# A graph network's node table built inside the dense stage, with its stores issued by SP

## The diff under test

The 98 pieces of T0 are built in `dense`. SP loads node rows straight into the 64 feature columns of 14 row buffers (14 pieces in its step 0, ten in each later step), and one step later issues their stores. GpSimd clears the last four columns once and copies the node types in, waits for all stores, and then scatters seven columns per step, from the 12th step on. 44 instead of 48 destination groups are gathered in `dense`. The four calls of `exact_thirds`, which stood between VectorE's row copies, now stand one after the other in `tables`.

```diff
-EARLY = 48
+EARLY = 44
...
-                sp.dma_start(types[:, :], node_type).then_inc(types_in, 16)
-
-                def body(st):
-                    if st.on():
-                        wait(sp, copied, st.n - (UT - 1), e.sp_passed)
-                        sp.dma_start(xin[st.s][:, :, :], node_rows(e.x, st.n * GN)).then_inc(x_in[st.s], 16)
-                run_groups(sp, body, UT, 0)
+                sp.dma_start(e.ntypes[:, :], node_type).then_inc(types_in, 16)
+                wait(sp, types_in, 16, e.sp_passed)
...
-                        act.wait_ge(copied, st.n + 1)
-                        act.wait_ge(typed, st.n + 1)
-                        act.dma_start(node_rows(e.T0, st.n * GN), row[st.s][:, :, :]).then_inc(row_out[st.s], 16)
...
-                        v.wait_ge(x_in[st.s], 16 * (st.k + 1))
-                        wait(v, row_out[st.s], 16 * st.k)
-                        v.tensor_copy(row[st.s][:, :, 0:D], xin[st.s][:, :, :]).then_inc(copied, 1)
-                        v.tensor_copy(row[st.s][:, :, D], types[:, bass.ds(st.n * RN, RN)]).then_inc(typed, 1)
-                    if st.n in thirds:
-                        exact_thirds(*thirds[st.n])
...
+                exact_thirds(e.bias_h, 0, e.bfo_cent[:, :])
+                exact_thirds(e.bias_h, 1, e.bfo_beta[:, :])
+                exact_thirds(e.bias_m, 0, e.W["b1_row"])
+                exact_thirds(e.bias_m, 1, b1_cent[:, :])
...
-        head = count * 71 // 99
+        UT = 14
+        row = [s.sb(f"row{i}", [P, RN, TW]) for i in range(UT)]
+        row_in, row_out, cleared, typed = s.sems("ri", UT), s.sems("ro", UT), s.sem("clr"), s.sem("typed")
+
+        def rows_at(n):
+
+            return range(0, UT) if n == 0 else range(min(NG, UT + 10 * (n - 1)), min(NG, UT + 10 * n))
+
+        head = count * 74 // 99
...
             def _(pool):
                 pairs = e.T0.rearrange("n (a b) -> (n a) b", b=2)
-                PACE = 6
+                for i in range(UT):
+                    pool.memset(row[i][:, :, D:TW], 0.0).then_inc(cleared, 1)
+                wait(pool, cleared, UT, e.pool_passed)
+                for n in range(NG):
+                    i = n % UT
+                    wait(pool, row_in[i], 16 * (n // UT + 1), e.pool_passed)
+                    pool.tensor_copy(row[i][:, :, D], e.ntypes[:, n * RN:(n + 1) * RN]).then_inc(typed, 1)
+                for i in range(UT):
+                    wait(pool, row_out[i], 16 * len(range(i, NG, UT)), e.pool_passed)
+                PACE, START = 7, 12
                 for c in range(CH):
                     if c % PACE == 0:
-                        wait(pool, den.x2_done, c // PACE, e.pool_passed)
+                        wait(pool, den.x2_done, START + c // PACE, e.pool_passed)
...
-                first = -(-CH // PACE)
+                first = START - (-CH // PACE)
...
             def _(sp):
                 for n in range(count + 6):
                     den.sync(sp, den.step(n))
+                    for r in rows_at(n - 1) if n else ():
+                        wait(sp, typed, r + 1, e.sp_passed)
+                        sp.dma_start(node_rows(e.T0, r * GN), row[r % UT][:, :, :]).then_inc(row_out[r % UT], 16)
+                    for r in rows_at(n):
+                        wait(sp, row_out[r % UT], 16 * (r // UT), e.sp_passed)
+                        sp.dma_start(row[r % UT][:, :, 0:D], node_rows(e.x, r * GN)).then_inc(row_in[r % UT], 16)
                     for k in stored_at(n):
```

More of the change, by code:

```diff
@@ L320, in build @@
         e.bias_h, e.bias_m = keep.sb("bias_h", [P, TU, 2, D], BF16), keep.sb("bias_m", [P, TU, 2, D], BF16)
+        e.ntypes = keep.sb("types", [P, NG * RN], I32)
         e.ones3 = keep.sb("ones3", [P, P], BF16)
@@ L346, in tables @@
 def tables(nc, e, dst_row, chunk_id, edge_id, src_idx, dst_idx, node_type, consts, weights):
-    UT = 9
     NB = -(-CH // P)
@@ L369, in tables @@
         dstf = s.sb("dstf", [P, NG, TU])
-        types = s.sb("types", [P, NG * RN], I32)
-        row = [s.sb(f"row{i}", [P, RN, TW]) for i in range(UT)]
-        xin = [s.sb(f"x{i}", [P, RN, D]) for i in range(UT)]
         pt = s.ps("pt", [P, P])
@@ L379, in tables @@
         local_done, idx_in, majored = s.sem("local_done"), s.sem("idx_in"), s.sem("majored")
-        x_in, copied, typed, row_out = s.sems("x_in", UT), s.sem("copied"), s.sem("typed"), s.sems("row_out", UT)
-        types_in, cleared = s.sem("types_in"), s.sem("cleared")
+        types_in = s.sem("types_in")
         with nc.Block() as block:
@@ L422, in _ @@
                 act.activation(sig[0:D, :], e.W["skip"][0:D, :], ACT.Sigmoid).then_inc(sig_e, 1)
-                def body(st):
-                    if st.on():
-                        act.wait_ge(copied, st.n + 1)
-                        act.wait_ge(typed, st.n + 1)
-                        act.dma_start(node_rows(e.T0, st.n * GN), row[st.s][:, :, :]).then_inc(row_out[st.s], 16)
-                run_groups(act, body, UT, 0)
-                for i in range(UT):
-                    act.wait_ge(row_out[i], 16 * len(range(i, NG, UT)))
             @block.vector
             def _(v):
-                for i in range(UT):
-                    v.memset(row[i][:, :, :], 0.0).then_inc(cleared, 1)
                 n = [0]
@@ L505, in exact_thirds @@
                     link(v.tensor_copy(to[:, :, half, :], total[:, :].unsqueeze(1).broadcast_to([P, TU, D])))
-                thirds = {16: (e.bias_h, 0, e.bfo_cent[:, :]), 32: (e.bias_h, 1, e.bfo_beta[:, :]),
-                          48: (e.bias_m, 0, e.W["b1_row"]), 64: (e.bias_m, 1, b1_cent[:, :])}
                 link(v.tensor_scalar(e.bq8[:, :], e.W["bq"], 1.0 / 8.0, None, ALU.mult))
[L510 to L514, removed]
-                        v.wait_ge(x_in[st.s], 16 * (st.k + 1))
-                        wait(v, row_out[st.s], 16 * st.k)
-                        v.tensor_copy(row[st.s][:, :, 0:D], xin[st.s][:, :, :]).then_inc(copied, 1)
-                        v.tensor_copy(row[st.s][:, :, D], types[:, bass.ds(st.n * RN, RN)]).then_inc(typed, 1)
-                    if st.n in thirds:
-                        exact_thirds(*thirds[st.n])
-                run_groups(v, body, UT, 0)
+                exact_thirds(e.bias_h, 0, e.bfo_cent[:, :])
+                exact_thirds(e.bias_h, 1, e.bfo_beta[:, :])
+                exact_thirds(e.bias_m, 0, e.W["b1_row"])
+                exact_thirds(e.bias_m, 1, b1_cent[:, :])
                 by_group = lambda t: t.rearrange("p (g u) -> p g u", u=TU)
```

## The computation

```python
edge_index = jnp.stack([src, dst])
h = jnp.maximum(_layernorm(x, axis=-1), 0.0)
x = x + _L0_gnn_ref(h, node_type_4, src, dst, edge_type_8, ...)   # typed attention over edges
h = jnp.maximum(_layernorm(x, axis=-1), 0.0)
x = x + _L1_gnn_ref(h, ..., src, dst)          # gated differences, out = relu(h_diff @ W_ffn.T + b_ffn)
h = jnp.maximum(_layernorm(x, axis=-1), 0.0)
x = x + _L2_gnn_ref(h, edge_index, ...)        # sum of neighbours, then a two-layer MLP
h = jnp.maximum(_layernorm(x, axis=-1), 0.0)
x = x + _L3_gnn_ref(h, ..., src, dst)          # four-headed attention, layer norm
return x
```

## Baseline

| | |
|---|---|
| median of three runs | 6149.94 us |
| profiled execution, its own time | 6132.38 us |
| span in the profile | 6130.6 us |
| TensorE busy | 4462.0 us (73%) |
| VectorE busy | 4410.6 us (72%) |
| ScalarE busy | 2448.5 us (40%) |
| GpSimd busy | 3591.4 us (59%) |
| moved by DMA | 725.15 MB, mean 118 GB/s |

### Its profile

The page is one execution under the profiler, slowest core; times in us unless marked ns, Lnnn a source line. Parts: engine busy times, 40 slices in busy tenths (PEclk is TensorE's granted clock), DMA queues, the critical chain, the costliest instruction groups (busy, mean ns, idle before and its releaser), DMA issues. The chain is left out here.

```text
span 6130.6 us, 72124 instructions
## 1 busy us (share of the span) xinstructions
PE 4462.0 (73%) x17616; PEld 2514.3 (41%) x17681; DVE 4410.6 (72%) x7837; ACT 2448.5 (40%) x7859; POOL 3591.4 (59%) x3943
## 2 busy tenths in 40 slices
PE   0567776669999996999755545555788778778776
PEld 0445554434444443666544432222333334434443
DVE  5677776668888887999766756555667666666666
ACT  0567775634434342555433332221222233333333
POOL 1555555546666650000266768886777757777776
PEclk9888887889999997999855555555778776777767
DMA  9333334433433435999633324443455522222221
GB/s 355 103 101 102 101 116 119 122 78 85 89 83 87 86 81 167 286 286 286 189 86 84 89 75 110 104 108 99 129 142 143 139 81 64 65 64 64 64 62 37
DMA packets 833422, 725.15 MB, mean 118 GB/s; under 512 B 535904, under 2 KB 543010, under 8 KB 832880
## 3 DMA queue, kind: packets, MB, share of 16 engines
q1 hardware_dynamic: 534000, 513.27, 28.7%
q0 software_dynamic: 101440, 90.01, 7.7%
q10 hardware_dynamic: 197568, 117.25, 6.2%
HBM read 450.28 MB, written 273.76 MB: 118 GB/s over the span
## 5 line engine op out<-in xcount | busy, mean ns | idle before, releaser
L1375 POOL DMA_INDIRECT df_hs<-u,keep_idx x392 | 418.6, 1068 | 878.9 <-POOLq L243 699.0
L889 POOL DMA_INDIRECT sc_xg<-t,keep_gather x392 | 437.8, 1117 | 325.4 <-DVE sc_h L196 163.9
L800 POOL DMA_INDIRECT t<-keep_ptr_pay,keep_scat_ptr x392 | 391.2, 998 | 404.9 <-DVE den_dx L621 171.5
L1375 POOL DMA_INDIRECT hd_gat<-u,keep_idx x392 | 471.8, 1204 | 155.9 <-issue 116.2
L1902 POOL DMA_INDIRECT out_x<-hd_x,keep_scat_out x392 | 454.6, 1160 | 140.7 <-issue 116.2
L1375 POOL DMA_INDIRECT ml_gat<-u,keep_idx x392 | 399.2, 1018 | 174.3 <-issue 91.4
L1375 POOL DMA_INDIRECT pr_gat<-sd,keep_idxsd x392 | 407.2, 1039 | 124.7 <-issue 70.1
L1536 PE MATMUL df_ps_p<-keep_weights,df_prod 64*128 64x64 f32 x784 | 189.8, 421 | 270.3 <-ACT df_junk_p L1519 175.1
L1058 PE MATMUL sc_ps_r<-sc_qx,keep_weights 128*64 128x512 f32 x784 | 360.9, 603 | 28.3 <-DVE sc_prod L970 24.6
L1364 PE MATMUL at_ps_m<-at_vx,keep_msg_twice 128*128 128x512 f32 x784 | 360.7, 603 | 22.9 <-DVE at_vx L1255 22.9
L2042 PE MATMUL hd_ps_h<-keep_weights,hd_xb 128*128 128x128 f32 x784 | 242.1, 408 | 133.9 <-DVE hd_wn L1985 112.6
(11 more groups left out here) (313 smaller groups left out, 12631.3 us busy)
## 6 DMA issues: line engine op xcount, KB each, us to landing
u<-den_dh SPq DMA_DIRECT2D x196, 256.0 KB
t<-tab_row ACTq DMA_DIRECT2D x98, 272.0 KB, 11.2
tab_x<-in_x SPq DMA_DIRECT2D x98, 256.0 KB
den_dx<-in_x SPq DMA_DIRECT2D x98, 256.0 KB
out_x<-den_dx SPq DMA_DIRECT2D x98, 256.0 KB
sc_et<-in_etype_row SPq DMA_DIRECT2D x98, 256.0 KB
at_v<-vt SPq DMA_DIRECT2D x196, 128.0 KB
at_et<-in_etype_row SPq DMA_DIRECT2D x98, 256.0 KB
```

What stands on the lines that cost most here:

```text
L800: pool.indirect_dma_start(pairs, bass.IndirectOffsetOnAxis(ap=e.scat_ptr[:, c:c + 1], axis=0), e.ptr_pay[:, c, :], None, bounds_check=NP * ...
L889: pool.indirect_dma_start(xg[i][:, u, :], None, e.T0, bass.IndirectOffsetOnAxis(ap=e.gather0[:, b.n, u:u + 1], axis=0), bounds_check=NP - ...
L1375: pool.indirect_dma_start(gat[i][:, u, :], None, table, bass.IndirectOffsetOnAxis(ap=idx_all[:, c:c + 1], axis=0), bounds_check=rows - 1, ...
```

## A guess before measuring

It took the table stage as bound by DMA and dense by the VectorE, ScalarE and TensorE loop, about 10.5 us a step. Terms: -117 + 59 + 8 = -50 us, giving 6100 us, 8 times in 10 between 6050 and 6152.

## On the chip

Slower: a run takes 2.1% more time than it did.

The changed kernel takes 6279.49 us (median of 8 runs, 6257.57 to 6295.23); the kernel before takes 6150.33 us (8 runs). The ratio is 1.0213, 95% interval 1.0193 to 1.0232. The profiled execution took 6263.61 us, with a span of 6261.3 us.

What follows compares the result with a forecast made beforehand.

Steps and rivals of the forecast that it cites:

- the early start: Ahead of dense: without the table's 98 loads in the queues, this should end near 50 us, 117 us removed from the path.
- the building of the table: In dense: 65 MB at 406 GB/s plus round trips, about 175 us against 116 us for eleven undisturbed steps; 59 us given back.
- the scatters: In dense: sevens cost GpSimd about 9.3 us a step, still fit and set nothing.
- the four groups: In scores: four more groups gather themselves, 16 gathers, with GpSimd 66% busy; 8 us added at most.
- The prediction's rival for a slower end: SP's in-order waits while building the table: 25 us an iteration, eleven take 275 us, end near 6200 us; slower overall: 0.12.

## Looking back

### Why the prediction was wrong

The forecast was 6100 us and faster; measured is 6279.49 us, slower by 2.1%. It named the early start, the building of the table, the scatters and the four groups as the terms of its sum. One was right, two were too small, and the one put at nothing, the scatters in sevens, is the main cause of the slower kernel.

**The early start: right.** Taking the table out of the first stage was to bring dense forward by 117 us, to 50 us. Dense's first addition starts at 53.9 instead of 167.5 us: 113.6 us.

**Scatters in sevens: the step that failed.** The prediction said that seven scatters per step, 9.3 us of GpSimd, still fit into a step of dense of 10.5 us and so set nothing. The 10.5 us were a mean that already held disturbed steps. Undisturbed, a step lasts 8.9 us: dense's first additions at 508.30 and 517.23 us in the changed kernel are two neighbouring ones. Six scatters (7.6 us) leave GpSimd a pause in such a step, seven (9.0 us) leave none, and two steps' scatters join to one run of 18 us. Around the end of such runs ScalarE and VectorE wait up to 10.1 us for TensorE's results, in most cases until about 2 us after GpSimd has stopped: 15 of the 17 runs of ten or more scatters come with such a wait of ScalarE of 3 us or more, and 3 of the 25 runs of up to seven. Under scatters a step takes 12.64 us instead of 10.52 us (steps 12 to 68), and from step 10 to step 68 the changed kernel needs 117.5 us more, nearly the whole 130.7 us between the two profiled spans.

This is the main cause, shown four ways. With the scatters in sevens and nothing else changed, the kernel before took 6163.95 us instead of 6000.73 us (ratio 1.0273, 1.0244 to 1.0302). With one scatter in seven left out, the changed kernel's steps fell to 9.56 us, and its ratio to 1.0075. With six per step as before but in runs of twelve, the kernel before took 6144.14 us in one run instead of 6000.73 us, its steps 12.08 us, so the unbroken run counts and not the number per step. With the writes of all scatters suppressed, the changed kernel's steps stayed at 12.74 us in one run, so it is not the landing of the data.

The prediction's rival for a slower end looked in the wrong place: it feared SP's waits at 25 us an iteration while the table is built. That part took 202 us for ten steps, and what made it longer than forecast was not the waits, as the run with loads into whole rows (below) shows.

**Building the table inside dense: right in kind, too small.** Forecast were 59 us given back, from 65 MB at 406 GB/s and some round trips. Measured are 98.3 us by step 10. The rate of 406 GB/s came from loads into whole rows of 64 columns; here they land in the first 64 of 68 columns, in pieces of 256 bytes, and the DMA engines are just as full (share 1.12) while they move 295 GB/s. With the loads landing in whole rows the ten steps took 155.1 us instead of 201.9 us, so 47 us hang on the pieces. The Trainium skill ("DMA: Bandwidth & Descriptors", section Why small descriptors are slow (HBM only)) names a fixed overhead in each packet, 27% for 256 bytes, as one of two causes. The trace agrees that such pieces cost, and the whole cost here is larger: 225 GB/s in the stretches of loads against 400 GB/s in those of stores, and 396 GB/s throughout with whole rows.

**Four more groups gathered in scores: too small.** The prediction counted 16 more gathers on an engine with time to spare, 8 us at most. Scores took 1061.3 us instead of 1043.9 us in the two traces, 17 us. On one other chip the difference is larger: 1056.1 and 1053.7 us in two variants of the changed kernel, 1005.4 and 996.8 us in two of the kernel before. What the prediction did not look at is the order. With 48 groups gathered in dense, groups that gather in scores and groups that don't alternate, and two of the former stand side by side once inside the stage; with 44 they do so nine times. Around these nine places three groups take 34.8 us on average in the changed kernel, three others 30.0 us, and ScalarE's copies into `sc_kv` wait 8 times for 65.7 us on signals put down to "remote", against 2 times for 28.3 us before. That the neighbours are the cause is read from the traces and not shown, as no run placed them otherwise. With 44 groups alone, the kernel before was slower by 0.2% (ratio 1.0020, 1.0001 to 1.0040); there dense has fewer gathers in the same steps, which the changed kernel, with its shorter stretch of gathers, mostly has not.

Without the scatters' cost the sum of the two traces would be 130.7 - 117.5 = 13 us slower, within 0.5%: the early start and the price of building the table nearly cancel. The run with one scatter in seven left out points the same way: 47 us slower than the kernel before on its chip, though with less work, and about as much as scores are longer there. So with a right judgement of the scatters alone the sum would have shown no gain.

What stays open is how GpSimd's run holds TensorE's results up: its writing of descriptors or the DMA engines' reading of them were not told apart, and GpSimd work that issues no DMA was not tried in the scatters' place. Nor is it told whether TensorE finishes late or only its signal comes late, as the ends of its rows are modelled. Length alone does not decide: in scores of the kernel before GpSimd's runs of 12 gathers last about 17 us, and in the whole stage only two waits of ScalarE put down to "remote" are longer than 4 us.

### What to carry to other kernels

Measure what an engine's work must fit into by the undisturbed step, from two neighbouring rows, and not by the mean of a stretch: the mean hides the steps that are already too long, and a unit more per step can close the last pause. Here a pause of GpSimd of 1.3 us per step, after six indirect scatters, was worth 2 to 3 us per step of the whole pipeline (12.64 us without the pause, 10.52 us in the kernel before, 9.56 us with one scatter in seven left out). When a transfer is moved, look at the shape of its pieces as well as its bytes: the four spare columns turned loads at about 400 GB/s into loads at 225 GB/s. When work moves to another stage, look at where it stands in that stage's order as well as at its amount.

### What the runs showed of the hardware that was not expected

- Waits for TensorE's results end with GpSimd's runs of indirect DMA: after runs of 14 scatters (18.0 us) ScalarE went on about 2 us after the last one, having waited 7.8 us in the case shown and up to 10.1 us; runs of up to seven with a pause behind them came with a wait of 3 us or more in 3 of 25 cases. TensorE's own rows show all transposes recorded 7 us before ScalarE goes on, and those that it waits for 9.4 us before.
- TensorE's clock was lower too: from 400 to 500 us its mean granted clock was 0.85, against 0.93 in the kernel before (1 stands for 2.4 GHz, 0.5 for 1.2 GHz). The long waits leave TensorE idle; what the clock alone cost was not tried.
- The same kernel took 6150.33, 6000.73 and 6131.17 us on the chips of this study, 2.5% apart. A gain or loss of that size between runs on different chips says nothing.
